# Adding the residuals inside the projection's PSUM group in a two-layer decoder kernel

## What was changed

- Mamba, the first cross attention and the two later attentions: the projection's PSUM group starts with a float32 matmul of the identity with the residual (`x_in`, `x_mix` or `x_res`, the last two with the next bias in them), and the projection accumulates onto it. `open_sum` and `out0` do so.
- VectorE's additions of residual and projection (in `mix`, `out0`, `out1`) are gone. Its statistics and its normalisation read the sum in PSUM.
- ScalarE copies the sum from PSUM to `x_mix` or `x_res` once the normalisation is done, ahead of its copy to `xT`, and signals `x_kept`. GpSimd's bias addition, the next writers of the bank and the first expert's accumulation wait for it.
- The turns of all four engines are written anew, the six filling matmuls ahead of `gate_y` of stream 0 go ahead of `open_sum`, and the two ahead of `queries0` of stream 0 are gone.
- One semaphore of the expert bias and one of the scan's preparation are shared or dropped.

Left out of the diff: most of the turns, declarations of semaphores, and the tables that name the steps.

```diff
@@ -164,7 +164,7 @@
 def attention(t, k):
     steps = [(name, t, k, j) for name in ("scores1", "max1", "probs", "values1") for j in range(2)]
-    return steps + [("scale_out", t, k), ("turn_out", t, k), ("out1", t, k), ("stats", t, 3 + k), ("norm", t, 3 + k)]
+    return steps + [("scale_out", t, k), ("open_sum", t, k), ("turn_out", t, k), ("out1", t, k), ("stats", t, 3 + k), ("norm", t, 3 + k)]
@@ -172,7 +172,7 @@
...
         steps += [(name, t, j) for name in ("keys0", "values_c", "context") for j in range(2)]
-    steps += [("steps", t)] + scan(t) + [("gate_y", t)]
+    steps += [("steps", t)] + scan(t) + [("open_sum", t, 0), ("gate_y", t)]
     if t == 0:
@@ -189,20 +189,20 @@
 TURNS = {
     "tensor": (
-        1, 1, 1, 1, 1, 1, 1, 3, 2, 1, 9, 1, 3, 1, 5, 4, 3, 1, 1, 1, 2, 1, 1, 1, 1, 2, 1, 1,
...
+        1, 1, 1, 1, 1, 1, 1, 1, 3, 1, 1, 1, 1, 1, 6, 1, 4, 1, 5, 4, 1, 1, 2, 1, 1, 1, 2, 1,
...
@@ -210,11 +210,10 @@
 WARM = {
-    ("gate_y", 0): 6,
+    ("open_sum", 0, 0): 6,
     ("norm", 0, 1): 3,
...
     ("probs", 0, 0, 0): 4,
-    ("queries0", 0, 0): 2,
     ("scores1", 0, 1, 0): 3,
@@ -596,17 +596,28 @@
...
+            def open_sum(t, k):
+
+                if k == 0:
+                    pe.wait_ge(scan_done[t], STEPS)
+                    mm(at(t, 2, D), ident, x_in[:, t, :], stop=False)
+                else:
+                    pe.wait_ge(biased[t], k + 1)
+                    pe.wait_ge(pT_ready[t], 2 * k + 1)
+                    mm(at(t, 0, D), ident, x_res[:, t, :], stop=False)
+
             def gate_y(t):
...
                 for c in range(NC):
-                    ins = mm(at(t, 2, D), y_sum[:, c, cols(t)], w_out[:, c, :], c == 0, c == NC - 1)
+                    ins = mm(at(t, 2, D), y_sum[:, c, cols(t)], w_out[:, c, :], False, c == NC - 1)
                 ins.then_inc(mamba_done[t], 1)
             def queries0(t, j):
...
                     pe.wait_ge(xT_ready[t], 2)
+                    pe.wait_ge(x_kept[t], 1)
                 else:
@@ -650,8 +661,11 @@
             def out0(t, j):
                 pe.wait_ge(o_ready[t], j + 1)
+                if j == 0:
+                    pe.wait_ge(biased[t], 1)
+                    mm(at(t, 1, D), ident, x_mix[:, t, :], stop=False)
                 for h in pairs(j):
-                    ins = mm(at(t, 1, D), OT0[:, h, cols(t)], w_o0[:, h, :], h == 0, h == HP - 1)
+                    ins = mm(at(t, 1, D), OT0[:, h, cols(t)], w_o0[:, h, :], False, h == HP - 1)
                 if j == 1:
@@ -666,6 +680,7 @@
             def queries_x(t):
                 pe.wait_ge(xT_ready[t], 5)
+                pe.wait_ge(x_kept[t], 3)
                 mm(at(t, 0, P), w_qkvx[:, 0:D], xT[:, cols(t)]).then_inc(q1_done[t], 1)
@@ -709,7 +724,7 @@
             def out1(t, k):
                 pe.wait_ge(o1T_ready[t], k)
-                mm(at(t, 0, D), O1T[:, cols(t)], w[("w_p1", "w_px")[k - 1]]).then_inc(attn_done[t], 1)
+                mm(at(t, 0, D), O1T[:, cols(t)], w[("w_p1", "w_px")[k - 1]], start=False).then_inc(attn_done[t], 1)
@@ -718,6 +733,7 @@
...
                     pe.wait_ge(xT_ready[t], (3, 6)[m])
+                    pe.wait_ge(x_kept[t], (2, 4)[m])
                     if m == 0 and slot == 0:
@@ -783,6 +799,10 @@
...
         def _(act):
             def norm(t, l):
+                if l in (1, 2, 4, 5):
+                    x_new, b = {1: (x_mix, 2), 2: (x_res, 1)}.get(l, (x_res, 0))
+                    act.wait_ge(xn_ready[t], l + 1)
+                    act.copy(x_new[:, t, :], at(t, b, D)).then_inc(x_kept[t], 1)
                 act.wait_ge(xnT_done[t], l + 1)
@@ -923,6 +943,8 @@
...
                     pool.wait_ge(xn_ready[t], l + 1)
+                    if l != 3:
+                        pool.wait_ge(x_kept[t], {1: 1, 4: 3}[l])
                     pool.wait_ge(loaded[name], 16)
@@ -979,18 +1001,23 @@
...
+            def source(t, l):
+                return {0: x_in[:, t, :], 1: at(t, 2, D), 2: at(t, 1, D), 3: x_res[:, t, :]}.get(l, at(t, 0, D))
+
             def stats_of(t, l):
-                src = (x_in, x_mix)[l] if l < 2 else x_res
+                src = source(t, l)
+                if l in (1, 2, 4, 5):
+                    dve.wait_ge(mamba_done[t] if l == 1 else attn_done[t], {1: 1, 2: 1, 4: 2, 5: 3}[l])
                 if l == 3:
                     dve.wait_ge(acc_done[t], E)
-                link(dve.bn_stats(stats[:, t, :], src[:, t, :]))
+                link(dve.bn_stats(stats[:, t, :], src))
                 link(dve.bn_aggr(mean_var[:, t, :], stats[:, t, :]))
...
             def norm(t, l):
-                src = (x_in, x_mix)[l] if l < 2 else x_res
+                src = source(t, l)
                 dve.wait_ge(rstd_ready[t], l + 1)
-                dve.tensor_scalar(xn[:, t, :], src[:, t, :], mean_var[:, t, 0:1], rstd[:, t:t + 1], ALU.subtract, ALU.mult).then_inc(xn_ready[t], 1)
+                dve.tensor_scalar(xn[:, t, :], src, mean_var[:, t, 0:1], rstd[:, t:t + 1], ALU.subtract, ALU.mult).then_inc(xn_ready[t], 1)
@@ -1067,8 +1094,6 @@
...
                     dve.tensor_copy(turn16[:], kc[:, K_TURN:K_COS]).then_inc(const_ready, 1)
-                dve.wait_ge(mamba_done[t], 1)
-                link(dve.tensor_tensor(x_mix[:, t, :], x_in[:, t, :], at(t, 2, D), ALU.add))
@@ -1087,13 +1112,6 @@
...
                     dve.tensor_tensor(rows_of(t, j), rows_of(t, j), of_half(row_sum, t, j).unsqueeze(2).to_broadcast([P, HP, S]), ALU.mult).then_inc(normed_dve[t], 1)
-
-            def out0(t, j):
-                if j == 0:
-                    return
-                dve.wait_ge(attn_done[t], 1)
-                dve.wait_ge(biased[t], 1)
-                link(dve.tensor_tensor(x_res[:, t, :], x_mix[:, t, :], at(t, 1, D), ALU.add))
@@ -1130,11 +1148,6 @@
...
-            def out1(t, k):
-                dve.wait_ge(attn_done[t], k + 1)
-                dve.wait_ge(biased[t], k + 1)
-                link(dve.tensor_tensor(x_res[:, t, :], x_res[:, t, :], at(t, 0, D), ALU.add))
-
             def route(t, m):
@@ -1192,6 +1205,7 @@
...
                     dve.wait_ge(gate_w[t], m + 1)
+                    dve.wait_ge(x_kept[t], (2, 4)[m])
                 else:
```

More of the change, by code:

```diff
@@ L191 @@
     "tensor": (
[4 rows of a table removed]
[4 rows of a table added]
     "scalar": (
[3 rows of a table removed]
[3 rows of a table added]
     "gpsimd": (
-        4, 2, 4, 1, 1, 2, 1, 1, 2, 4, 4, 4, 2, 2, 2, 2, 2, 4),
+        8, 1, 1, 5, 2, 1, 1, 3, 3, 3, 1, 1, 2, 1, 2, 2, 1, 2, 1, 3),
     "vector": (
-        0, 1, 10, 2, 1, 1, 2, 1, 1, 2, 7, 4, 4, 1, 1, 3, 6, 4, 1, 1, 4, 2, 9, 2, 2, 1, 2, 4,
-        1, 3, 2, 1, 1, 4, 2, 7, 1, 1, 2, 2, 1, 2, 3, 1, 3, 2, 1, 1, 4, 2, 2, 1, 2, 7, 1, 7,
-        1, 6, 1, 1, 1, 1),
[3 rows of a table added]
 }
 WARM = {
-    ("gate_y", 0): 6,
+    ("open_sum", 0, 0): 6,
     ("norm", 0, 1): 3,
@@ L224 @@
 WARM_COLUMNS = 512
-WARM_BANK = {"gate_y": 2, "queries0": 2, "scores0": 0, "probs": 2, "values0": 0, "up": 0, "project1": 0, "scores1": 1, "values1": 2,
+WARM_BANK = {"open_sum": 2, "queries0": 2, "scores0": 0, "probs": 2, "values0": 0, "up": 0, "project1": 0, "scores1": 1, "values1": 2,
              "turn_out": 3, "out1": 0, "queries_x": 0}
@@ L363, in build @@
         wstep_ready, const_ready = signals("wstep_ready const_ready")
-        z_done, bc_done, split_ready, soft_step, delta_ready = by_stream("z_done bc_done split_ready soft_step delta_ready")
+        z_done, split_ready, soft_step, delta_ready = by_stream("z_done split_ready soft_step delta_ready")
+        bc_done = signal("bc_done")
         b_spread, c_spread, c_copied, decay_ready, bu_done, scan_done, hc_done, y_added = by_stream(
@@ L370, in build @@
         bias0_ready = signal("bias0_ready")
-        [normed_dve] = by_stream("normed_dve")
+        normed_dve, x_kept = by_stream("normed_dve x_kept")
         kv0_done, kv0_ready = by_stream("kv0_done kv0_ready")
@@ L380, in build @@
         up_done, tanh_done, h0_done, h1_act, h1_dve, down_done, acc_done = by_stream("up_done tanh_done h0_done h1_act h1_dve down_done acc_done")
-        gateT_done, gateT_ready, b2_done, b2_added = by_stream("gateT_done gateT_ready b2_done b2_added")
+        gateT_ready, b2_done, b2_added = by_stream("gateT_ready b2_done b2_added")
         dve_step = signal("dve_step")
@@ L522, in steps_of @@
                     pe.wait_ge(u_ready, NC)
-                    step_inputs(t).then_inc(bc_done[t], 1)
+                    step_inputs(t).then_inc(bc_done, 1)
                     pe.wait_ge(wstep_ready, 1)
@@ L748, in expert_bias @@
                 pe.wait_ge(gate_w[t], 2)
-                pe.transpose(at(t, b, P)[0:E], gate[:, t, :], ident).then_inc(gateT_done[t], 1)
+                pe.transpose(at(t, b, P)[0:E], gate[:, t, :], ident).then_inc(b2_done[t], 1)
                 pe.wait_ge(gateT_ready[t], 1)
@@ L777, in _ @@
             fill(bank(5), WARM_CONV)
```

(10 more changed lines are left out.)

## The program it belongs to

```python
x = x + _L0_attn_ref(_layernorm(x, axis=-1), ...)    # Mamba: conv, selective scan, gate, y @ out_proj_w
x = x + _L0_xattn_ref(_layernorm(x, axis=-1), ctx_1024, mask_BxS2_bk0, ...)   # 16 heads of 64; out @ Wo + bo
x = x + _L0_ffn_ref(_layernorm(x, axis=-1), ...)     # 8 experts, top 2, silu(gate) * up
x = x + _L1_attn_ref(_layernorm(x, axis=-1), ...)    # rotary causal attention, 16 heads of 8; out @ Wproj + bproj
x = x + _L1_xattn_ref(_layernorm(x, axis=-1), ctx_1024, ctx_1024, ...)        # 16 heads of 8; out @ Wo + bo
x = x + _L1_ffn_ref(_layernorm(x, axis=-1), ...)     # 8 experts, top 2, relu

def _layernorm(x, axis=-1, eps=1e-05):
    m = jnp.mean(x, axis=axis, keepdims=True)
    v = jnp.var(x, axis=axis, keepdims=True)
    return (x - m) / jnp.sqrt(v + eps)
```

## The kernel as it stood

| | |
|---|---|
| time, median of 3 runs | 170.89 us (170.38 to 171.66) |
| profiled execution: its own span, slowest core | 169.2 us |
| spans of the 8 cores | 164.4 to 169.2 us |
| TensorE matmul (PE) busy | 149.1 us, 88%, of which filling matmuls 11.6 us |
| VectorE (DVE) busy | 122.3 us, 72% |
| ScalarE (ACT) busy | 74.7 us, 44% |
| GpSimd (POOL) busy | 39.5 us, 23% |

### One profiled run, no edit

How to read it: one execution, slowest core, us unless ns; L and a number is a source line. 1 busy time by engine, 2 the same in 40 slices (tenths; PEclk the granted TensorE clock), 3 DMA queues, 4 the chain that set the end, 5 groups by cost and what they waited for, 6 DMA issues and landing times.

```text
span 169.2 us, 3605 instructions; the slowest of 8 cores (164.4 to 169.2 us)
## 1 busy us (share of the span) xinstructions
PE 149.1 (88%) x1379; PEld 119.8 (71%) x1379; DVE 122.3 (72%) x337; ACT 74.7 (44%) x202; POOL 39.5 (23%) x57
## 2 busy tenths in 40 slices
PE   7698579889897996999997799899799899889994
PEld 2386558676384773999986399686469779788993
DVE  2245799989999996479976997886795765545852
ACT  3136798916976690053260062342137136142310
POOL 5200066850877366200203000201200200100000
PEclk9999999999999999599999999999999999999999
DMA  5899999994000000000000000000000000000001
GB/s 84 249 299 360 326 343 365 336 343 151 0 4 0 4 2 0 0 4 0 0 6 0 4 0 4 0 2 0 0 6 0 4 0 0 4 0 0 0 4 31
DMA packets 2195, 12.40 MB, mean 73 GB/s; under 512 B 377, under 2 KB 1026, under 8 KB 1666
## 3 DMA queue, kind: packets, MB, share of 16 engines
q1 hardware_dynamic: 1744, 11.71, 21.4%
q10 hardware_dynamic: 434, 0.47, 1.1%
HBM read 12.04 MB, written 0.13 MB: 72 GB/s over the span
## 4 chain that ended last, share of the span: by engine, by line
issue 27%; PE 25%; DVE 9%; POOL 3%; ACT 0%; POOLq 0%; DVEq 0%
PE ps L458 24%; DVE swept L1010 2%; POOL rstd L919 1%; DVE xn L993 1%; PE ps L472 1%; POOL swept L938 1%; DVE ps L1002 1%; DVE late L1104 1%; POOL scores L947 1%; PE ps L637 1%; POOL x_res L927 0%; DVE x_res L1197 0%; DVE Kx L1047 0%; DVE stats L986 0%; DVE row_sum L1083 0%
## 5 line engine op out<-in xcount | busy, mean ns | idle before, releaser
L458 PE MATMUL ps<-xT,pack_moe 128*128 128x128 f32 x256 | 35.8, 286 | 0.4 <-ACT xT L787 0.4
L458 PEld LDWEIGHTS ps<-xT,pack_moe 128*128 128x128 f32 x256 | 32.4, 198 | 2.2 <-issue 2.1
L938 POOL TENSOR_TENSOR swept<-swept,c_copy 128x512 f32<-128x512 f32 x16 | 20.3, 1271 | 31.0 <-DVE swept L1010 29.1
L809 ACT ACTIVATE decay<-late,pack_mamba 128x128 f32<-128x128 f32 x64 | 20.3, 393 | 2.3 <-DVE late L1033 2.3
L919 POOL TENSOR_TENSOR rstd<-var_eps,half 128x1 f32<-128x1 f32 x12 | 6.6, 549 | 62.4 <-DVE var_eps L988 62.4
L1010 DVE TENSOR_TENSOR_SCAN swept<-decay,ps 128x512 f32<-128x512 f32 x16 | 19.5, 1221 | 1.7 <-DVE ps L1002 0.5
L1197 DVE SCALAR_TENSOR_TENSOR x_res<-ps,gate,x_res 128x128 f32<-128x128 f32 x32 | 11.1, 348 | 9.6 <-PE ps L458 8.6
L787 ACT COPY xT<-ps 128x128 f32<-128x128 f32 x12 | 3.1, 266 | 32.5 <-PE ps L472 32.5
L458 PE MATMUL ps<-swept,ident 128*128 128x256 f32 x54 | 14.8, 396 | 2.0 <-POOL swept L938 1.9
L458 PE MATMUL ps<-pack_moe,pack_front 128*128 128x128 f32 x96 | 14.2, 284 | 0.2
L458 PE MATMUL ps<-pack_moe,swept 128*128 128x128 f32 x96 | 13.8, 279 | 0.0
(11 more groups left out here) (162 smaller groups left out, 259.6 us busy)
## 6 DMA issues: line engine op xcount, KB each, us to landing
pack_moe<-in_moe SPq DMA_DIRECT2D x1, 4120.0 KB, 34.7
pack_moe<-in_moe SPq DMA_DIRECT2D x1, 3076.0 KB, 23.8
pack_attn<-in_attn SPq DMA_DIRECT2D x1, 1088.0 KB, 13.9
pack_keys<-in_keys SPq DMA_DIRECT2D x1, 1024.0 KB, 9.8
pack_attn<-in_attn SPq DMA_DIRECT2D x1, 514.0 KB, 24.0
pack_front<-in_steps SPq DMA_DIRECT2D x1, 512.0 KB, 7.0
pack_attnx<-in_attnx SPq DMA_DIRECT2D x1, 385.0 KB, 14.2
pack_shape<-in_shape SPq DMA_DIRECT2D x1, 326.0 KB, 11.6
```

Of the source, the lines that this page charges most:

```text
L458: return pe.matmul(out_ap, lhsT, rhs, start=start, stop=stop)
L809: ins = act.activation(decay[:, s % RING, i, c, :], delta[:, c, cols(t)], ACT.Exp, scale=a_neg[:, c, n:n + 1])
L938: pool.tensor_tensor(weighed[:, s % RING], state[:, s % RING], c_rows, ALU.mult).then_inc(hc_done[t], 1)
```

## Forecast, written ahead of the run

Around the norms, TensorE's load (88% busy) and its standstill behind the norm chain were taken as bounds. From 170.9 us, -1.3 + 0.5 = -0.8 us, and 0.4 us less for VectorE's lower load, gave 169.7 us, range 167.2 to 172.2 us.

## Timing with the edit

The edit cost 1.8% of the run time.

The changed kernel takes 173.69 us (median of 4 runs, 173.36 to 174.77), beside 170.81 us for the kernel before (170.38 to 171.66). The ratio is 1.0177, with a 95% interval of 1.0132 to 1.0222: slower by 1.3% to 2.2%, and by 2.9 us between the medians. Ratios here leave out slow runs, mostly those over 1.5% above the fastest of their kernel, so a ratio can differ from the quotient of two medians.

A forecast was written before the change was run, and what follows sets the result against it.

The forecast's parts named there:

- A norm gets 0.32 us shorter by the addition that goes: In the norms' chain: one VectorE addition less, 0.32 us each; the last norm and about three more exposed ones, 1.3 us gained.
- Eight identity matmuls less two fillings: On TensorE: 2.3 us added, 0.9 us dropped, 1.4 us more; most go ahead of the projection, so 0.5 us charged.
- ScalarE's copy hides behind the transpose: In the norms: the new PSUM-to-SBUF copy, about 0.27 us, starts with the 0.33 us transpose and hides behind it.
- GpSimd's bias addition starts later by one copy: On GpSimd, after the norm: the bias addition starts one copy later; nothing counted for it.
- The new turns shift waits by a microsecond or so either way: Dense stretch from scan to second attention: waits may shift about 1 us either way; VectorE's lower load gains 0.4 us.
- The strongest way to the other side: TensorE's extra 1.4 us paid in full, chain gain lost in covered waits, turns cost one more: about 173 us; slower by over 1%: 0.17.

## Afterwards

### Why the prediction missed: the turns, not the operations

The forecast was 169.7 us, range 167.2 to 172.2 us; measured were 173.69 us for 170.81 us before, a ratio of 1.0177 (1.0132 to 1.0222).

**The main cause of the outcome is the new order of the turns in the front of the kernel**, from the first scan to stream 0's first attention. With the new operations and the turns of before the kernel took 0.9928 of the time of before (0.9874 to 0.9982; by the medians of all runs 0.9987); with the old turns in the front only, 1.0023 (0.9994 to 1.0051). The order does harm in two places:

1. In the first scan GpSimd's weighing now runs beside a VectorE instruction that makes the attention mask from two SBUF tensors. That instruction takes 1.28 us for 0.29, and the scan's first eight steps 16.2 us for 15.2. Holding GpSimd back with one wait until the mask is written brought both back and the ratio to 1.0072 (1.0035 to 1.0109). Cores with the full clock then needed 147.5 us from the first scan on, in place of 148.7.
2. GpSimd adds the bias to the kept residual (0.46 us) right ahead of the softmax scaling that TensorE waits for. Before, it did so 4.35 us ahead of that scaling and then stood idle for 1.9 us. Through the delay VectorE starts its own half of the scaling first, and GpSimd's takes 1.49 us for 1.04. TensorE stands still for 1.9 us in place of 1.1, and on three of eight cores the granted clock falls from 1.00 to 0.50 near 58 us. Moving the addition one step back undid the delay and brought the ratio to 1.0045 (1.0016 to 1.0074), with no fall near 58 us. Cores with the full clock got no faster by it, so this harm is done through the clock.

Each of the two was tried alone, not both together; if their gains add up, the ratio would be 0.994 (an estimate from 1.0177, 1.0072 and 1.0045), about that of the old turns. That the longer standstill lets the clock fall rests on these falls, on three, three, two and two of eight cores (at 55.8 to 58.9 us) in the four traces with the late addition and none in the four traces without, and on the granted clock over ten runs. The falls at 95 to 99 us on three cores of the changed kernel did not occur with the old front or with the wait for the mask, and once (93.9 us) with the moved addition; what sets them was not isolated. With the old turns in the front only, two cores fell near 122 us instead, and whether the new turns behind the front cost anything stays open.

Point by point:

- *A norm gets 0.32 us shorter by the addition that goes, and about four of them count: -1.3 us.* The addition is gone and its place in the chain with it, but the normalisation reads PSUM and takes 0.41 us for 0.35, so the last norm's chain from VectorE's first instruction to the transpose got 0.26 us shorter. With the old turns TensorE's wait for normalised tiles went from 2.4 us to 1.4 to 1.8 us. The direction was right, and the size too large.
- *Eight identity matmuls less two fillings, of which a third is paid: +0.5 us.* With the old turns all of them are there, and the time from the first scan to the end is 147.3 us on cores with the full clock, for 147.7 us before. This term and the one above were put at -0.8 us together and are -0.4 us by that measure, -1.2 us (-0.3 to -2.2 us) by the ratio of 0.9928, and -0.2 us by the medians of all runs. What part of TensorE's load is paid was not measured by itself.
- *ScalarE's copy hides behind the transpose.* So it is: in the changed kernel's last norm it ran from 147.47 to 147.74 us and the transpose from 147.49 to 147.82 us.
- *GpSimd's bias addition starts later by one copy, and nothing is counted for it.* This failed, though not by the copy. With the old turns the addition starts 29.3 us behind the start of the first scan, for 29.4 before, so waiting for the copy cost it nothing. In the changed kernel it starts at 35.4 us, because its turn is now behind one more weighing, and there it is on the chain to TensorE.
- *The new turns shift waits by a microsecond or so either way, and bring 0.4 us by VectorE's lower load.* This is the step that failed most. The new turns cost 2.5%, about 4 us, by the ratios (1.0177 / 0.9928), and 3.0 us by the medians of all runs; VectorE was not relieved but busy for 122.8 us, and for 120.9 us with the old turns. The forecast read the diff of the turns as numbers; written out as steps for each engine they would have shown that GpSimd's product of the wide keys goes behind the scan and its bias addition ahead of the scaling. Nor had it any term for the clock, although the rows of before had a slice at half speed.
- *The strongest way to the other side: TensorE's load is paid in full and the turns cost one more, about 173 us.* The time came near, but by luck: by this way the new operations alone would have cost 1.4 us, and with the old turns the kernel was no slower than before; and the turns cost 3 to 4 us, not one.

### What to carry to other kernels

An operation and the order that it comes with are two changes: price them apart, and write out the order of each engine as steps, not as counts. Moving a GpSimd step is not free because GpSimd is only 23% busy; look at which VectorE instructions with two SBUF inputs, or casts, it will run beside, which of the two starts first, and whether it lands ahead of a step that TensorE waits for. On eight cores compare the time behind a common event, and apart from that count the falls of the clock: a fix can bring 1.3% by the clock alone while no undisturbed core gets faster.

### What the runs showed of the hardware

- A VectorE instruction over two SBUF tensors (128x256 bf16) took 0.29 us beside an idle GpSimd and 1.28 us beside a GpSimd multiplication of SBUF tensors: it started 0.14 us after that one and ended 0.16 us after its end. With GpSimd held off by a wait it took 0.29 us again. The Trainium skill, "SBUF — State Buffer", section "Who interferes with whom", says that a VectorE instruction with two SBUF inputs contends with a GpSimd instruction that reads SBUF, that the shared ports are an exclusive lock, and that the order of issue decides which one is blocked. The trace agrees, 1.28 us beside 0.29.
- It goes either way. Of a pair of scalings with two SBUF inputs (128x512 float32), one on each engine, the one that started second was the long one: VectorE's took 1.31 us behind GpSimd's and 0.72 us ahead of it; GpSimd's took 1.49 us behind VectorE's and 1.04 us ahead of it.
- A VectorE instruction with one input from SBUF and one from PSUM (128x512 float32) took 0.68 or 0.69 us beside a GpSimd instruction as without one.
- Casts of a 32x128 float32 tile to bf16 took 0.89 and 0.99 us beside GpSimd instructions, for 0.27 and 0.22 us. The same section counts casts among the operations that can take the shared ports. The trace agrees in direction, and with the old turns they took 0.27 and 0.22 us again, but no run took these two apart.
- TensorE's granted clock fell to half, 1.2 for 2.4 GHz, after a stretch in which it was busy for 2.01 of 4 us. Each fall after 40 us cost a core of the kernel before or of the changed one 1.3 to 1.6 us. Single falls at 31 to 34 us cost next to nothing: in the kernel with the moved addition the four cores with one needed 148.9 to 149.0 us from the first scan on, and the three without one 148.8 us. VectorE was busy for 3.18 of the 3.40 us of such a fall. One core of the kernel with two filling matmuls more had the half clock there for 6.8 us and needed 150.2 us, for 148.6 to 148.7. The Trainium skill, "TensorE: Matmul & The Clock Gate", Part 1, says that the default state is the throttled one and that activity releases it; that fits the falls behind the half-idle stretch.
- Cores of one execution differ: of eight cores of the changed kernel, with the same instructions and the same standstill of 1.9 us, three had the fall of the clock near 58 us and five had not.
- A normalisation of 128x128 float32 on VectorE took 0.41 us from PSUM and 0.35 us from SBUF; the statistics took 0.30 us from PSUM and 0.29 us from SBUF.
